# Softmax attention whose tiles are transposed before the division by their row sums

**Profiler page.** The page is one execution under the profiler, slowest core; times in us unless marked ns, Lnnn a source line. Parts: engine busy times, 40 slices in busy tenths (PEclk is TensorE's granted clock), DMA queues, the critical chain, the costliest instruction groups (busy, mean ns, idle before and its releaser), DMA issues.

```text
span 222.8 us, 4289 instructions
## 1 busy us (share of the span) xinstructions
PE 214.5 (96%) x1228; PEld 141.5 (63%) x1228; DVE 183.9 (83%) x328; ACT 169.8 (76%) x311; POOL 148.6 (67%) x143
## 2 busy tenths in 40 slices
PE   7997889999999999999999999999999999999994
PEld 6684748656665767657676666647686566656552
DVE  0789998779988699779997799797997799898761
ACT  2687977869688787869698687878878696868751
POOL 2647977786787577966787687866777843843420
PEclk9999999999999999999999999999999999999999
DMA  5107330365106531185104551085200751010102
GB/s 159 72 0 200 79 100 3 108 177 141 47 4 195 135 99 49 43 236 145 47 0 140 151 133 47 0 231 153 61 27 1 188 141 47 0 47 0 50 0 94
DMA packets 8716, 19.78 MB, mean 89 GB/s; under 512 B 1536, under 2 KB 2048, under 8 KB 8704
## 3 DMA queue, kind: packets, MB, share of 16 engines
q1 hardware_dynamic: 8416, 19.50, 31.6%
q10 hardware_dynamic: 288, 0.14, 0.2%
HBM read 4.43 MB, written 4.19 MB: 39 GB/s over the span
## 4 chain that ended last, share of the span: by engine, by line
PE 85%; DVE 6%; DMA 4%; ACT 1%; POOL 1%; issue 0%; SPq 0%; ACTq 0%; DVEq 0%
PE ps_flip L663 25%; PE ps_scores L601 25%; PE ps_y L616 12%; PE ps_y L620 8%; PE ps_misc L628 6%; PE ps_misc L687 4%; PE ps_misc L702 3%; DVE neg_max L496 2%; DMA phi_ll<-lo 2%; DMA vec<-vectors_dram 2%; DVE pt_lo L566 1%; PE ps_misc L607 1%; PE ps_misc L709 1%; DVE phi_ll L484 1%; DVE g_parts L550 1%; ACT L403 1%
## 5 line engine op out<-in xcount | busy, mean ns | idle before, releaser
L316 POOL TENSOR_SCALAR probs<-probs,inv_sum 128x1024 f32<-128x1024 f32 x64 | 72.2, 1127 | 58.3 <-DVE inv_sum L518 58.2
L566 DVE SCALAR_TENSOR_TENSOR pt_lo<-ps_flip,pt_hi 128x512 f16<-128x512 f32 x128 | 82.2, 684 | 25.3 <-ACT pt_hi L446 24.3
L446 ACT ACTIVATE pt_hi<-ps_flip 128x512 f16<-128x512 f32 x128 | 69.7, 597 | 31.6 <-PE ps_flip L663 31.5
L496 DVE TENSOR_REDUCE neg_max<-ps_scores 128x1 f32<-128x1024 f32 x64 | 77.7, 1214 | 0.6 <-PE ps_scores L601 0.5
L663 PEld LDWEIGHTS ps_flip<-ident,probs 128*128 128x128 f32 x512 | 56.9, 141 | 24.7 <-issue 10.3
L455 ACT ACTIVATE probs<-ps_scores,neg_max 128x1024 f32<-128x1024 f32 x64 | 71.8, 1122 | 0.0
L663 PE MATMUL ps_flip<-ident,probs 128*128 128x128 f32 x512 | 68.4, 277 | 3.4 <-POOL probs L316 1.6
L601 PE MATMUL ps_scores<-phi_hh,theta_hl 128*128 128x512 f32 x128 | 45.5, 436 | 0.5 <-DVE phi_ll L484 0.3
L601 PE MATMUL ps_scores<-phi_ll,theta_hl 128*128 128x512 f32 x128 | 40.1, 394 | 0.0
L616 PE MATMUL ps_y<-pt_hi,g_parts 128*128 128x512 f16 (+1 forms) x128 | 32.7, 378 | 0.0
L601 PEld LDWEIGHTS ps_scores<-phi_ll,theta_hl 128*128 128x128 f32 x128 | 24.1, 188 | 5.6
(11 more groups left out here) (77 smaller groups left out, 159.6 us busy)
## 6 DMA issues: line engine op xcount, KB each, us to landing
x_in<-x_in_dram SPq DMA_DIRECT2D x16, 256.0 KB, 3.1
out_dram<-resid SPq DMA_DIRECT2D x15, 256.0 KB, 2.0
phi_hh<-hi SPq DMA_DIRECT2D x14, 256.0 KB, 4.4
phi_ll<-lo SPq DMA_DIRECT2D x14, 256.0 KB, 4.0
theta_hl<-hi SPq DMA_DIRECT2D x7, 256.0 KB, 3.4
theta_hl<-lo SPq DMA_DIRECT2D x7, 256.0 KB, 3.1
out_dram<-resid SPq DMA_DIRECT2D x1, 192.0 KB, 2.0
w_tp<-w_tp_t_dram ACTq DMA_DIRECT2D x1, 128.0 KB, 3.4
```

The lines of the kernel that those rows point to most:

```text
L316: nc.gpsimd.tensor_scalar(out=p[:, :], in0=p[:, :], scalar1=inv_sum[:, at:at + 1], scalar2=1.0, op0=ALU.mult, op1=ALU.mult).then_inc(probs ...
L446: nc.scalar.activation(pt_hi[ring][:, c * HALF_TILES:(c + 1) * HALF_TILES, slot * P:(slot + 1) * P], ps_flip[c][:, :].rearrange("p (a n) - ...
L496: nc.vector.tensor_reduce(out=neg_max[:, k % STEPS:k % STEPS + 1], in_=ps_scores[k % 2][:, :], op=ALU.max, axis=AX.X, negate=True).then_in ...
L566: nc.vector.scalar_tensor_tensor(out=pt_lo[ring][where], in0=ps_flip[c][:, :].rearrange("p (a n) -> p a n", n=P), scalar=PROB_SCALE, in1=p ...
```

**Timings so far.**

| | before |
|---|---|
| median of 3 runs | 225.02 us (224.7 to 225.25) |
| the profiled execution's own time | 224.65 us |
| its span | 222.8 us |
| TensorE (PE) busy | 214.5 us, 96% |
| VectorE (DVE) busy | 183.9 us, 83% |
| ScalarE (ACT) busy | 169.8 us, 76% |
| GpSimd (POOL) busy | 148.6 us, 67% |
| chain that ended last | PE 85%, DVE 6%, DMA 4%, ACT 1%, POOL 1% |
| product of tile and 1/sum on POOL (L316) | 64 times, 72.2 us |
| `y_norm` on ACT (L394) | 16 times, 10.9 us |
| granted TensorE clock | full in all 40 slices of the span |

**Computes.**

```python
g = (jnp.einsum('bchw,oc->bhwo', x, w_g) + b_g).reshape(B, N, Ci)            # Ci = 64
theta = (jnp.einsum('bchw,oc->bhwo', x, w_theta) + b_theta).reshape(B, N, Ci)
phi = (jnp.einsum('bchw,oc->bohw', x, w_phi) + b_phi[:, None, None]).reshape(B, Ci, N)
att = jax.nn.softmax(jnp.einsum('bnc,bcm->bnm', theta, phi), axis=-1)
y = jnp.einsum('bnm,bmc->bnc', att, g).reshape(B, H, W, Ci)
out = jnp.einsum('bhwc,oc->bohw', y, w_out) + b_out[:, None, None]
inv = bn_gamma / jnp.sqrt(bn_var + BN_EPS)
out = out * inv[:, None, None] + (bn_beta - bn_mean * inv)[:, None, None]
return x + out
```

**Change tried.** For tiles 0 to 59 the product of tile and 1/sum is gone; the transposes wait for exp alone. 1/sum is made once for each half (128x4) and written by one DMA to a row in DRAM, 16 bytes for each partition. A second DMA reads this row of 512 numbers onto all 128 partitions (`inv_all`). The weighted sum is then multiplied by `y_unit` and `inv_all` in one VectorE instruction, in place of ScalarE's scaling; `in1` is read with a stride of four elements. The last four tiles are treated as before. SyncE's list is written out in full instead of being a loop.

```diff
+            def inv_to_row(h):
+                if not 0 <= h < HALVES - 1:
+                    return
+                at = h * HALF_TILES % STEPS
+                sp.wait_ge(inv_sum_ready, h + 1)
+                wait(sp, inv_spread[h % 2], 16 * (h // 2))
+                sp.dma_start(inv_row[h % 2].rearrange("(p t) -> p t", p=P),
+                             inv_sum[:, at:at + HALF_TILES]).then_inc(inv_in_row, 16)
+
+            def inv_to_all(h):
+                if not 0 <= h < HALVES - 1:
+                    return
+                sp.wait_ge(inv_in_row, 16 * (h + 1))
+                wait(sp, y_scaled, h - 1)
+                sp.dma_start(inv_all[h % 2][:, :],
+                             inv_row[h % 2].unsqueeze(0).to_broadcast([P, BANK])).then_inc(inv_spread[h % 2], 16)
             def image(it, k):
                 b, r = image_at(it, k), (k // MT) % 2
+                inv_to_row(2 * b - 1)
                 store(it, k - 2 * MT + HALF_TILES)
...
+                inv_to_all(2 * b - 1)
                 store(it, k - MT)
...
+                inv_to_row(2 * b)
+                inv_to_all(2 * b)
...
@@ Pool
-                if exists(t, TILES):
+                if in_last_half(t) and t < TILES:
...
@@ ScalarE
-                h = half_at(it, k - 10)
-                if j % HALF_TILES == 2 and exists(h, HALVES - 2):
-                    act.wait_ge(y_unit_ready, image_at(it, k - 10) + 1)
-                    scale_y(h, (k - 10) // MT % 2, ps_y[:, :], slice(0, BANK))
-                if tile_is(it, k, TILES + 1):
-                    scale_y(HALVES - 2, 1, ps_y[:, :], slice(0, BANK))
@@ VectorE
+            def scale_y(h, half, r, image, spread):
+                dve.wait_ge(y_unit_ready, image + 1)
+                dve.wait_ge(inv_spread[half], spread)
+                dve.wait_ge(y_ready, h + 1)
+                nc.vector.scalar_tensor_tensor(
+                    out=y_norm[:, :].rearrange("c (t p) -> c t p", p=P),
+                    in0=ps_y[:, :].rearrange("c (t p) -> c t p", p=P), scalar=y_unit[:, r:r + 1],
+                    in1=inv_all[half][:, :].rearrange("c (p t) -> c t p", t=HALF_TILES),
+                    op0=ALU.mult, op1=ALU.mult).then_inc(y_scaled, 1)
...
-                if exists(t, TILES):
+                if exists(t, TILES) and ((k - 1) % HALF_TILES == HALF_TILES - 1 or in_last_half(t)):
                     at = (k - 1) % STEPS
+                    cols = slice(at, at + 1) if in_last_half(t) else slice(at + 1 - HALF_TILES, at + 1)
                     dve.wait_ge(probs_ready, t + 1)
-                    nc.vector.reciprocal(inv_sum[:, at:at + 1],
-                                         row_sum[:, at:at + 1]).then_inc(inv_sum_ready, 1)
+                    nc.vector.reciprocal(inv_sum[:, cols], row_sum[:, cols]).then_inc(inv_sum_ready, 1)
+
+                h = half_at(it, k - 10)
+                if j % HALF_TILES == 2 and exists(h, HALVES - 2):
+                    scale_y(h, (k - 10) // HALF_TILES % 2, (k - 10) // MT % 2, image_at(it, k - 10),
+                            it * (8 * STEPS // HALF_TILES) + 16 * ((k - 10) // MT + 1))
+                if tile_is(it, k, TILES + 1):
+                    scale_y(HALVES - 2, 0, 1, B - 1, 8 * HALVES)
@@ TensorE
-                    pe.wait_ge(probs_scaled, t + 1)
+                    if in_last_half(t):
+                        pe.wait_ge(probs_scaled, t - LAST_HALF + 1)
+                    else:
+                        pe.wait_ge(probs_ready, t + 1)
```

More of the change, by code:

```diff
@@ L56, in build_nonlocal_attention @@
     WARM_UP = 6
+    LAST_HALF = TILES - HALF_TILES
     LAST_PIECES = (slice(0, BANK - P), slice(BANK - P, BANK))
@@ L117, in build_nonlocal_attention @@
         y_norm = sbuf("y_norm", [P, BANK], F32)
+        inv_row = [nc.dram_tensor(f"inv_row{i}", (BANK,), F32).ap() for i in range(2)]
+        inv_all = [sbuf(f"inv_all{i}", [P, BANK], F32) for i in range(2)]
         ps_scores = [psum(f"ps_scores{i}", [P, N]) for i in range(2)]
@@ L176, in build_nonlocal_attention @@
         inv_sum_ready = sem("inv_sum_ready")
+        inv_in_row = sem("inv_in_row")
+        inv_spread = [sem(f"inv_spread{i}") for i in range(2)]
         probs_scaled = sem("probs_scaled")
@@ L204, in tile_is, with in_last_half @@
             return isinstance(it, int) and tile_at(it, k) == t
+        def in_last_half(t):
+            return isinstance(t, int) and t >= LAST_HALF
         def is_first(image):
@@ L271, in image @@
                     restack(phi_ll[1 - r], CI, lo, CI, 1 - r)
-            image(0, 0)
-            image(0, MT)
-            with sp.Fori(1, B // 2 - 1) as it:
+                inv_to_row(2 * b)
+                inv_to_all(2 * b)
+            for it in range(B // 2):
                 image(it, 0)
                 image(it, MT)
-            image(B // 2 - 1, 0)
-            image(B // 2 - 1, MT)
             store(B // 2, -2 * MT + HALF_TILES)
@@ L311, in step @@
                 t = tile_at(it, k - 1)
-                if exists(t, TILES):
+                if in_last_half(t) and t < TILES:
                     p = probs[(k - 1) % PROB_RING]
                     at = (k - 1) % STEPS
-                    hold(inv_sum_ready, t + 1)
+                    hold(inv_sum_ready, HALVES - 1 + t - LAST_HALF + 1)
                     nc.gpsimd.tensor_scalar(out=p[:, :], in0=p[:, :], scalar1=inv_sum[:, at:at + 1],
```

**Effect.** Run time went up by 0.69%.

The changed kernel took 226.53 us (median of 20 runs, 226.25 to 227.1) against 224.91 us for the kernel before (20 runs, 224.58 to 226.38). The ratio is 1.0069, 95% interval 1.006 to 1.0078: slower by 1.6 us. The spans of the two profiled executions are 224.8 and 222.8 us, 2.0 us apart.

A forecast was written before the change was run, and what follows sets the result against it. It took TensorE's back-to-back matmuls as the bound: 225.0 us less 0.6 for the start and 0.6 for the last image, plus 0.6 for six images, gave 224.4; likeliest 224.3 us, range 223.1 to 226.6.

The forecast's parts named there:

- slower as its weaker side: Whole kernel: slower by over 0.3% got chance 0.26, against 0.44 for faster and 0.30 for within 0.3%.
- the term of the VectorE pass: VectorE gains fifteen two-operand passes like the residual pass, 0.73 us each, and loses three of four reciprocals.
- just fits: Second half of an image: `pt_lo` moves from 105.87 to about 106.55, its halves still in time for the `ps_flip` transposes.
- 0.1 us was counted: Next image's first tiles, where small g steps follow: the VectorE delay costs 0.1 us in each of six images.
- VectorE's idle time: First half of an image: VectorE's idle time takes the new pass.
- The 16-byte DMAs: Between 1/sum of a half and its scaling: both DMAs have some 19 us, against a few us each.
- The start: Before TensorE becomes the limit: removing Pool's multiply gains 0.6 us, with Pool reaching `lo` and restacks earlier as part.
- three of the four: TensorE's four waits for Pool, 1.6 us in all: three lie on tiles that lose the multiply.
- VectorE holds the next tile soon after: Around 29.75 us: VectorE, busy without a gap, holds the next tile, so the start counts only 0.6 us.
- the earlier `lo`: Start: Pool reaches `lo` and the restacks earlier, part of the start's 0.6 us gain, with no size of its own.
- The end: Last image: a gain of 0.6 us from two waits for Pool.
- The strongest way to the other side: Every image: VectorE becomes the limit, 0.3 us stall per half through `ps_flip`, 228.0 us; slower by over 0.3% had 0.26.

**Why the prediction was wrong.**

The prediction was 224.3 us, most likely faster, with slower as its weaker side. The kernel took 226.53 us, inside the range but on the other side of the kernel before.

**The main cause.** Against the kernel before, the profiled span of the changed kernel gained 1.31 us in the start and lost 2.79 us in six images (between the first and the last of the matmuls that spread `g_peak`, which stand once in each image after the first) and 0.52 us in the end. The loss comes from the strided operand, which makes the new VectorE pass 1129 ns long (median). Reading the same 512 numbers of `inv_all` in their own order, with all instructions, waits and DMAs kept, brought the pass to 744 ns and the kernel from 226.53 to 223.88 us, below the kernel before (ratio 0.9953, 0.9936 to 0.9969). By the spans the stride costs 2.7 us: 2.31 us in six images (156.79 against 154.48 us) and 0.41 us in the end. The Trainium skill (Advanced Engine Details and Errata, section SBUF Cachelines) says that SBUF is read in lines of 16 bytes and that at least two accesses to a line are needed for full speed. The trace agrees: at 16 bytes from element to element the pass took 1129 ns, at 8 bytes 744 ns, as with adjacent elements.

**The step that failed** was the term of the VectorE pass, which the prediction counted as fifteen passes of 0.73 us each, the length of the residual pass. The residual pass has the same operation, number of elements and memories, but reads adjacent elements. The diff had the stride in plain sight. The sum looked at how much room VectorE has and found that 0.73 us "just fits" before the transposes in the second half of an image; so a pass 0.4 us longer had to become a stall of TensorE in each image, and it did: 0.46 us an image where 0.1 us was counted. In the timeline the transposes behind the second convolution start 1.11 us after it in place of 0.86 us and last 1.25 us in place of 1.04 us.

**What held, and what only came out right.** In the first half of an image VectorE's idle time takes even the long pass: no transposes there came later. With the pass at 744 ns the six images cost 0.48 us, 0.08 each, against 0.1 forecast, but not at the forecast place. The prediction put this delay at the next image's first tiles; measured, it is in the transposes that were said to fit, which lasted 1.11 us against 1.04 us with ScalarE scaling and no VectorE pass. That the size agrees is luck. The 16-byte DMAs cost nothing that can be seen: without them, and with the division left out, the kernel took 226.87 us and six images 156.77 us.

**The start** was counted as a gain of 0.6 us and gave 1.31 us. All four waits of TensorE for Pool's product lie there, in the kernel before at 29.75 us (0.81 us) and at:

```profile
21.84 1.09 PE L663 MATMUL ps_flip<-ident,probs 128*128 128x128 f32 x8 [0.24 <-POOL probs L316]
...
24.47 1.09 PE L663 MATMUL ps_flip<-ident,probs 128*128 128x128 f32 x8 [0.17 <-POOL probs L316]
...
26.93 1.09 PE L663 MATMUL ps_flip<-ident,probs 128*128 128x128 f32 x8 [0.43 <-POOL probs L316]
```

The prediction had read three of the four on tiles that lose the product; all four do. It was right that VectorE holds the next tile soon after: at 28.83 us TensorE now waits 0.83 us for `pt_lo`. What it did not price is the DMA behind Pool: it named the earlier `lo` as a part of the gain, without a size. Before, the second image's scores waited until 31.02 us for the DMA of `phi_ll`, and that DMA for `lo`, which Pool made late because the products stand ahead of it in its list; now `lo` was done 5.9 us earlier. By these rows, with the waits for Pool's product gone and the DMA as late as before, the scores would still have started at 31.02 us, while the changed kernel starts them at 29.75 us. No run separates the two.

**The end** was counted as a gain of 0.6 us, from two waits for Pool in the last image, and became a loss of 0.52 us. None of the four measured waits lies there. With ScalarE scaling in place of VectorE (division left out) the end gained 0.38 us, so Pool's product was worth less than counted. The pass itself, for which the prediction had no term in the last image, cost 0.9 us: it stands behind `pt_lo` in VectorE's list, where ScalarE had done it in parallel, and TensorE waits 0.47 us for `y_norm`. With the 744 ns pass the end is 0.11 us longer than before.

**The strongest way to the other side** was named as VectorE becoming the limit in every image through `ps_flip`, at 0.3 us for each half and 228.0 us. Its mechanism is what happened, but only in one half of each image, and its cause, the long pass, was not seen; the chance given to it was too small.

**What to carry to other kernels.**

Price a moved operation from a row with the same access pattern, not only the same operation and size; a transposed read in `rearrange` is part of its cost, and the reordering can't be pushed into a DMA of 4-byte elements for free (268.0 us here). No run had both the short pass and every number in its right row at less than the time before. When VectorE has just room enough for a pass, what the pass is too long goes nearly whole into the pace of TensorE (0.39 us in the pass, 0.385 us in each image). When work is taken from an engine off the critical path, follow what its list makes next: here `lo` and its DMA had to come earlier too before the removed waits could show as time. A view of waits can be silent on a stall: compare the starts of the same matmuls in one image, before and after.

**What the runs showed of the hardware.**

- A VectorE pass over 128x512 float32 with one PSUM and one SBUF operand took 744 ns (mean) with the SBUF operand read at distances of 4 or 8 bytes, and 1129 ns (median) at 16 bytes: 0.75 ns more for each element.
- Writing 512 float32 to DRAM from 128 partitions took the DMA under 4 us in 128 elements of 16 bytes and 9.8 us in 512 elements of 4 bytes, counted to the issue of the DMA that waited for it; with fifteen such writes the kernel took 268.0 us against 226.53 us with the 16-byte ones, a part of it under a lower granted clock (0.5 to 0.8 in twelve of forty slices).
